# b0 rows ahead of the turned v, and part of the softplus moved from VectorE to GpSimd

## The chip, the cores and the metric

The kernel runs on one core of a Trainium2 chip. The metric is the device time of one execution in microseconds, as the median of several runs. The core has five engines with a queue each, which work through their instructions in order and meet only at semaphores: TensorE (PE in the profile; its weight loads are shown as PEld), VectorE (DVE), ScalarE (ACT), GpSimd (POOL) and SyncE (SP), which here only issues DMAs.

## The reference, cut to what matters

The input x is four images of 32 x 32 positions with 64 channels, in float32. Three blocks follow one another, each added to its input.

The first is a convolution with a selective scan. x is group-normalized; a 3 x 3 depthwise convolution over 128 inner channels and a silu give xa; a second projection gives z. For each position a step size is made:

```
delta = softplus(dts @ w_dt + b_dt)          # dts, B and C from xa @ w_xproj
h = h * exp(delta * A) + (delta * u) * B     # over 1024 positions, 16 states, in 4 directions
y = sum over states of h * C,  plus u * D
```

The four directions are added, normalized over the channels, multiplied by silu(z) and projected back to 64 channels. The second block is an attention of each image over its own 1024 positions, without weights: softmax(n @ n^T) @ n with n the layer norm of the result so far. The third is a mixture of eight experts with the best two chosen by a router.

The softplus is computed as max(v, 0) + log(1 + e) with e = exp(-|v|). Since 1 + e is rounded, the kernel takes the rounding error (1 + e) - 1 - e from the logarithm: this is the correction of which the change speaks.

## The kernel before, in words

One program without a planner: each engine's queue is written out by hand as a sequence of calls of small helpers, and the order of the work is the order in these queues. All four images' fronts (normalization, convolution, xa and z) are made first. After that the images go through a loop of steps. Step b runs the attention and the experts of image b and, beside them, the scan, the projection and the keys of image b + 1, and it prepares image b + 2. Two steps run in a loop with all of this (`more` is true: they prepare the images with the indices 2 and 3, the third and the fourth), one more step has no image left to prepare, and a tail does the attention and the experts of the last image.

What the change touches, in the order of a step:

- **softplus of image b + 2.** ScalarE makes e (L391) and 1 + e in `sp_a` (L393, in `softplus_exp`). VectorE makes (1 + e) - 1 - e in `sp_a` (L1083, `softplus_low`). ScalarE makes log(1 + e) in `sp_ln` (L396, `softplus_log`). VectorE takes the error from it (L1092, `softplus_ln`) and, in `softplus`, adds max(v, 0) to get `delta` (L1099), then a flag (`marg` and `dead`, L1103 and L1104), which tells whether all states but the first die out.
- **b0 rows.** `b0_rows` on TensorE (L685, with the matmuls at L581) makes the first state's row of B, spread over all channels, in the PSUM tile pA. VectorE multiplies it with delta (`db`, L1108 in `scan_inputs`) and makes the scans' four inputs from that (`forward_inputs`, L1121 to L1126).
- **keys of image b + 1.** VectorE makes x2, the first block's result (L1199, `norm1`), and from it the layer norm (L1230 to L1245; `ln_v` is L1236) in the tile v1. TensorE turns v1 into the PSUM tile pB (L788, `keys`). ScalarE copies the high halves of the keys as float16 (L449 and L451), VectorE makes the low halves (L1255).
- **scores and attention.** TensorE makes the scores of image b + 1 (L802 and L803) in units of 128 x 512; ScalarE makes their exponentials (L458); TensorE multiplies them with v (L812). In between, in TensorE's queue, stand the count of dead channels (L697, which waits for `dead`), and two units later the sums (L704 and L705, which wait for `db` and for GpSimd's product). VectorE runs the scans meanwhile (L1140 to L1154) and then reads the attention's output (`attended`, from L1261).
- **GpSimd.** In the loop it has a single instruction an image, the product of the B and C rows of 16 states (L302, `state_products`), which waits for x2 of the image and for the copies of the rows by ScalarE (L400 and L401).
- **gated tokens.** VectorE makes eight tiles of gated tokens (L1307), TensorE turns each (L847), ScalarE copies each (L481), and the experts' matmuls follow (L863). The projection of image b + 1 (L772 on TensorE, its copy L438 on ScalarE, turned at L780) stands among them.

Before the loop, TensorE turns v1 of image 0 after the last front and makes the b0 rows of image 1 after that (L919 to L921).

Of the kernel before, what the change touches and what calls it, by code (L numbers as in the profile page):

```python
# [12 lines left out]
ALU = mybir.AluOpType  # L13
ACT = mybir.ActivationFunctionType
AX = mybir.AxisListType

B, H, W, C = 4, 32, 32, 64
# [16 lines left out]
def hybrid_block(nc, x, w_in, conv_w, conv_b, w_xproj, w_dt, b_dt, A_log, D_param, ln_w, ln_b, w_out,  # L34
# [4 lines left out]
    with ExitStack() as ctx:  # L39
# [63 lines left out]
        def big(name):  # L103
# [76 lines left out]
            moe_made half_done x_done stored  # L180
            x_turned q_turned g_turned live_delta live_w live_bc live_decay live_vec live_clear live_sum norm_vec
            cw_loaded ones_made cw_spread high_by_vector first_abs first_exp first_log first_one""".split()
# [92 lines left out]
        def _(pool):  # L275
# [29 lines left out]
            state_products(0)  # L305
            with pool.Fori(0, B - 1) as b:
                pool.wait_ge(s["x2_vec"], b + 1)
                state_products(b + 1)


        @block.scalar
        def _(act):
# [76 lines left out]
            def softplus_exp(b):  # L389
                act.wait_ge(s["softplus_parts"], 4 * b - 3)  # L390
                act.activation(sp_exp[:], sp_abs[:], ACT.Exp, scale=-1.0).then_inc(s["softplus_parts"], 1)  # L391
                act.wait_ge(s["softplus_parts"], 4 * b - 2)
                act.activation(sp_a[:], sp_exp[:], ACT.Copy, bias=1.0).then_inc(s["softplus_parts"], 1)  # L393

            def softplus_log(b):
# [130 lines left out]
            def step(b, more):  # L526
# [24 lines left out]
                if more:  # L551
                    states(b + 2, pA)
                gated_tokens(b, 2, 4)
                projected(b + 1)
                gated_tokens(b, 4, J)
# [22 lines left out]
        def _(pe):  # L578
# [339 lines left out]
            front(B - 1)  # L918
            keys(0)  # L919
            pe.wait_ge(s["c_copied"], 2)  # L920
            b0_rows(1, pA)  # L921
            pe.wait_ge(s["front_read"], 4 * B)

            def step(b, more):
# [38 lines left out]
                experts(b, 0)  # L963
                experts(b, 1)
                keys(b + 1)
                experts_tokens(b, 0)
                experts_tokens(b, 1)
                if more:
                    pe.wait_ge(s["c_copied"], b + 3)
                    b0_rows(b + 2, pA)  # L970

# [26 lines left out]
        def _(dve):  # L998
# [343 lines left out]
            def step(b, more):  # L1342
# [5 lines left out]
                inner_norm(b + 1)  # L1348
                gated_tokens(b, (6, 7))
                if more:  # L1350
                    softplus_low(b + 2)
                norm1(b + 1)
                if more:
                    softplus_ln(b + 2)
                keys(b + 1)
                finished(b)
# [37 lines left out]
```

## Time and profile before

| | us |
|---|---|
| median of 3 runs | 305.23 |
| the three runs | 302.16, 305.23, 305.82 |
| the profiled execution, whole | 303.01 |
| its span, first to last instruction | 301.3 |
| TensorE busy | 271.3 (90%) |
| VectorE busy | 227.8 (76%) |
| ScalarE busy | 190.4 (63%) |
| GpSimd busy | 16.6 (5%) |

The profile is of one execution. Busy time is the time in which an engine's instructions ran; a timeline lists them in order of time with the start and the length of each group; an entry in brackets at a line's end is the time that the engine sat idle before it, and the engine, tile and line that released it. No bracket means that it followed the instruction before it on its engine. Starts of neighbours on one engine can lie up to about 0.1 us before the end of the one ahead.

### The profile page before, as it was taken

Reading aid. Unit: us, or ns where it says so; the run is one execution under the profiler, and the core shown is the slowest. Engines: PE = TensorE matmul, PEld = TensorE weight load, DVE = VectorE, ACT = ScalarE, POOL = GpSimd, SP = SyncE. Lnnn points to the kernel's source line nnn. Section 1 sums busy time; section 2 is a strip of 40 time slices with the busy share of each in tenths; the row PEclk is TensorE's granted clock in tenths of the full one; section 3 lists DMA queues with packets and bytes.
Section 4 is the critical chain, followed back from the end, with each engine's and each line's share of the span. In section 5 each row is a group of like instructions: output and inputs, shape, how many; then the busy total and the mean of one; then the engine's idle time right before and its main releaser. Section 6 shows DMA issues by size and latency. Waiting matters only on the chain.

```text
span 301.3 us, 3843 instructions
## 1 busy us (share of the span) xinstructions
PE 271.3 (90%) x1151; PEld 125.2 (42%) x1151; DVE 227.8 (76%) x507; ACT 190.4 (63%) x336; POOL 16.6 (5%) x22
## 2 busy tenths in 40 slices
PE   7999979698979999988999998899998879898896
PEld 6544433233432246455222454642235355223563
DVE  2653999973579997889999999899999868106561
ACT  2537999966595776884658499655772744661161
POOL 8100300000200000011000000300000000000000
PEclk9799999999999999899999999999999879999899
DMA  3300000000000000000000000000000000000000
GB/s 91 96 0 2 1 0 0 1 2 0 1 0 2 0 0 1 1 2 0 36 0 0 0 0 0 0 35 0 2 0 3 0 0 0 36 0 2 2 0 35
DMA packets 3530, 2.65 MB, mean 9 GB/s; under 512 B 2229, under 2 KB 2617, under 8 KB 3514
## 3 DMA queue, kind: packets, MB, share of 16 engines
q1 hardware_dynamic: 3514, 2.45, 2.7%
q8 instruction: 8, 0.13, 0.2%
q14 instruction: 8, 0.07, 0.1%
HBM read 1.40 MB, written 1.05 MB: 8 GB/s over the span
## 4 chain that ended last, share of the span: by engine, by line
PE 39%; DVE 37%; issue 12%; ACT 10%; DVEq 1%; POOL 0%; ACTq 0%; POOLq 0%
PE pC L812 5%; PE pC L649 4%; PE pB L772 3%; PE pB L755 3%; PE pD L847 3%; PE pD L802 2%; PE pB L736 2%; DVE xpad L1307 2%; PE pC L660 2%; DVE hs L1141 2%; DVE ln_p L1230 2%; PE pD L803 2%; PE pC L837 2%; DVE hs L1140 2%; PE pA L881 2%
## 5 line engine op out<-in xcount | busy, mean ns | idle before, releaser
L458 ACT ACTIVATE probs<-pD 128x512 f32<-128x512 f32 x64 | 37.6, 594 | 29.1 <-PE pD L803 28.7
L812 PE MATMUL pC<-probs,v 128*64 128x512 f32 x128 | 34.5, 616 | 0.9 <-issue 0.5
L802 PE MATMUL pD<-keys_hl 128*128 128x512 f16 x64 | 24.6, 384 | 3.2 <-ACT probs L458 2.6
L803 PE MATMUL pD<-keys_lh,keys_hl 128*128 128x512 f16 x64 | 24.3, 379 | 0.0
L649 PE MATMUL pC<-xpad,wconv_pair 128*128 128x512 f32 x48 | 22.1, 610 | 0.4 <-DVE wconv_last L1053 0.2
L847 PE MATMUL pD<-ident,xpad 128*128 128x128 f32 x128 | 18.6, 285 | 2.5 <-DVE xpad L1307 1.2
L1307 DVE TENSOR_TENSOR xpad<-xpad,gate 128x512 f32<-128x512 f32 x32 | 19.9, 685 | 0.1
L481 ACT ACTIVATE probs<-pD 128x512 f32<-128x512 f32 x32 | 17.5, 595 | 2.5 <-PE pD L847 2.5
L302 POOL TENSOR_TENSOR bcp_t<-hs 16x1024 f32<-16x1024 f32 x4 | 9.4, 2358 | 175.1 <-DVE x L1199 110.6
L802 PEld LDWEIGHTS pD<-keys_hl 128*128 128x128 f16 x64 | 6.2, 97 | 30.9 <-ACT probs L458 21.4
L847 PEld LDWEIGHTS pD<-ident,xpad 128*128 128x128 f32 x128 | 14.3, 145 | 9.1 <-issue 8.2
L736 PE MATMUL pB<-hs,center 128*128 128x512 f32 x32 | 15.5, 605 | 1.6 <-DVE hs L1153 1.6
L863 PE MATMUL pC<-probs,expert 128*64 128x256 f32 x128 | 14.7, 382 | 0.0
L649 PEld LDWEIGHTS pC<-xpad,wconv_pair 128*128 128x128 f32 x48 | 9.2, 197 | 11.9 <-issue 10.4
L812 PEld LDWEIGHTS pC<-probs,v 128*64 128x64 f32 x128 | 6.6, 134 | 16.1 <-issue 16.1
L458 ACT ACTIVATION_READ_ACCUMULATOR probs<-pD 128x1 f32 x64 | 12.7, 198 | 0.0
L772 PE MATMUL pB<-q,wout 128*64 128x256 f32 x32 | 8.2, 643 | 3.9 <-DVE q L1194 3.9
L660 PE MATMUL pC<-xpad,wconv_last 64*128 64x512 f32 x48 | 11.7, 610 | 0.0
L1261 DVE TENSOR_REDUCE o_d<-o_s 128x8 f32<-128x16 f32 x4 | 0.7, 164 | 14.4 <-ACT probs L458 14.4
L863 PEld LDWEIGHTS pC<-probs,expert 128*64 128x64 f32 x128 | 8.8, 137 | 4.7 <-issue 0.7
L442 ACT ACTIVATE ln_l<-ln_v 128x8 f32<-128x8 f32 x8 | 1.7, 208 | 14.2 <-DVE ln_v L1236 14.2
L736 PEld LDWEIGHTS pB<-hs,center 128*128 128x128 f32 x32 | 5.7, 189 | 10.6 <-issue 8.2
(240 smaller groups left out, 579.1 us busy)
## 6 DMA issues: line engine op xcount, KB each, us to landing
x_tok<-in_x_dram SPq DMA_DIRECT2D x4, 256.0 KB, 2.9
out_dram<-x SPq DMA_DIRECT2D x3, 256.0 KB, 2.1
out_dram<-x SPq DMA_DIRECT2D x2, 128.0 KB, 1.7
w_in<-in_L_conv_w_in_dram SPq DMA_DIRECT2D x2, 64.0 KB
expert<-in_L_ffn_expert_w_dram SPq DMA_DIRECT2D x2, 64.0 KB
bias_blk<-in_L_ffn_expert_b_dram SPq DMA_DIRECT2D x8, 2.0 KB
wout<-in_L_conv_w_out_dram SPq DMA_DIRECT2D x1, 32.0 KB
wxp<-in_L_conv_w_xproj_dram SPq DMA_DIRECT2D x1, 18.0 KB
```

What stands on the lines that cost most here:

```text
L458: act.activation(probs[:, m, half(hh)], pD[:, half(u % 2)], ACT.Exp, scale=KEY_SCALE ** -2, accum_out=o_s[:, m, hh:hh + 1]).then_inc(s["pr ...
L481: act.activation(xgT[:, :, j * P:j * P + P], pD[:, half(j % 2)].rearrange("d (t p) -> d t p", p=P), ACT.Copy).then_inc(s["xgT_ready"], 1)
L649: pe.matmul(pC[:, half(hh)], wconv_pair[:, dy, :], image_rows(slice(0, P), b, hh, dy, 0), start=dy == 0, stop=False)
L660: last = pe.matmul(pC[:, half(hh)], wconv_last[part[hh], dy, :], image_rows(part[hh], b, hh, dy, 2 - hh), start=False, stop=dy == 2)
L736: last = pe.matmul(pB[:, half(hh)], center[:], views[k][:, hh * H // 2:(hh + 1) * H // 2, :], start=first, stop=False)
L772: last = pe.matmul(dst[:, :, ps], wout[:], slots[:, hh * J // 2:(hh + 1) * J // 2, ps], start=True, stop=True)
L802: pe.matmul(bank, own, keys_hl[:, half(hh)], start=True, stop=False)
L803: pe.matmul(bank, own, keys_lh[:, half(hh)], start=False, stop=True).then_inc(s["sc_made"], 1)
L812: last = pe.matmul(pC[hh * C:hh * C + C, 0:HALF], v1[:, m, 0:C], probs[:, m, half(hh)], start=m == 0, stop=m == J - 1)
L847: last = pe.transpose(pD[:, j % 2 * HALF + t * P:j % 2 * HALF + t * P + P], xg[j % (J // 2)][:, t * P:t * P + P], ident[:])
L863: last = pe.matmul(pC[k * C:k * C + C, hh * HALF:hh * HALF + 2 * P], expert[:, t, :], xgT[:, t, first * P:(first + 2) * P], start=t == 0, ...
L1307: dve.tensor_tensor(xg[j % len(xg)].rearrange("p (e c) -> p e c", e=E), n3[:, j:j + 1, :].to_broadcast([P, E, C]), gate[:, j, :].unsqueeze ...
```

## The change

Three edits.

- TensorE makes the b0 rows of image b + 2 ahead of the turned v of image b + 1 (and, before the loop, the b0 rows of image 1 ahead of the turned v of image 0). They stood behind the turned v and, in the loop, behind the experts' turned tokens.
- For the images with the indices 2 and 3, (1 + e) - 1 - e is split: ScalarE takes 1 from 1 + e (`take_one`, a copy with bias -1 in place, between the fourth gated token and the projection's copy), and GpSimd subtracts e, after x2 of the image before. GpSimd's product of the states of the same image comes after this and waits, besides, for the first high half of the keys. VectorE's `softplus_low` for these images is gone.
- VectorE's `softplus_ln` for these images, with a wait for GpSimd's subtraction, moves from the place between the layer norm and the keys to the place behind the keys.

```diff
             pool.wait_ge(s["delta_ready"], 1)
             state_products(0)
-            with pool.Fori(0, B - 1) as b:
-                pool.wait_ge(s["x2_vec"], b + 1)
-                state_products(b + 1)
+            pool.wait_ge(s["x2_vec"], 1)
+            state_products(1)
+            with pool.Fori(0, B - 2) as b:
+                pool.wait_ge(s["one_taken"], b + 1)
+                pool.wait_ge(s["x2_vec"], b + 2)
+                pool.wait_ge(s["bcp_ready"], b + 2)
+                pool.tensor_tensor(sp_a[:], sp_a[:], sp_exp[:], ALU.subtract).then_inc(s["scan_vec"], 1)
+                pool.wait_ge(s["scan_vec"], SCAN_VEC * (b + 2) + 1)
+                pool.wait_ge(s["keys_high"], 4 * b + 5)
+                state_products(b + 2)
...
+            def take_one(b):
+                act.wait_ge(s["softplus_parts"], 4 * b - 1)
+                act.activation(sp_a[:], sp_a[:], ACT.Copy, bias=-1.0).then_inc(s["one_taken"], 1)
...
                 gated_tokens(b, 2, 4)
+                if more:
+                    take_one(b + 2)
                 projected(b + 1)
...
             front(B - 1)
-            keys(0)
             pe.wait_ge(s["c_copied"], 2)
             b0_rows(1, pA)
+            keys(0)
...
                 experts(b, 1)
+                if more:
+                    pe.wait_ge(s["c_copied"], b + 3)
+                    b0_rows(b + 2, pA)
                 keys(b + 1)
                 experts_tokens(b, 0)
                 experts_tokens(b, 1)
-                if more:
-                    pe.wait_ge(s["c_copied"], b + 3)
-                    b0_rows(b + 2, pA)
...
                 gated_tokens(b, (6, 7))
+                norm1(b + 1)
+                keys(b + 1)
                 if more:
-                    softplus_low(b + 2)
-                norm1(b + 1)
-                if more:
+                    dve.wait_ge(s["scan_vec"], SCAN_VEC * (b + 2) + 1)
+                    dve.sem_inc(s["dve_seen"], 1)
                     softplus_ln(b + 2)
-                keys(b + 1)
                 finished(b)
```

## Rows read from the trace of the kernel before

**Rows 1.** The page, busy us, share of the span and instructions of each engine.

```profile
PE 271.3 (90%) x1151; PEld 125.2 (42%) x1151; DVE 227.8 (76%) x507; ACT 190.4 (63%) x336; POOL 16.6 (5%) x22
```

**Rows 2.** Timeline, VectorE, first pass: start, length, instruction, count, idle before it.

```profile
131.39 1.22 DVE L1083 SCALAR_TENSOR_TENSOR sp_a<-sp_a,sp_exp 128x1024 f32<-128x1024 f32 x1
133.48 0.69 DVE L1199 TENSOR_TENSOR x<-x_tok,pB 128x512 f32<-128x512 f32 x1 [0.87 <-PE pB L780]
...
139.25 1.22 DVE L1092 SCALAR_TENSOR_TENSOR sp_ln<-sp_ln,sp_a 128x1024 f32<-128x1024 f32 x1
140.59 0.68 DVE L1255 SCALAR_TENSOR_TENSOR keys_lh<-pB,keys_hl 64x512 f16<-64x512 f32 x1
...
144.14 1.22 DVE L1099 CUSTOM_DVE_ANT_0 delta<-sp_ln,sp_pos 128x1024 f32<-128x1024 f32 x1
...
145.65 0.15 DVE L1104 TENSOR_SCALAR dead<-marg 128x1 f32<-128x1 f32 x1
```

**Rows 3.** Timeline, ScalarE, first pass.

```profile
123.65 1.06 ACT L393 ACTIVATE sp_a<-sp_exp 128x1024 f32<-128x1024 f32 x1
124.61 1.25 ACT L428 ACTIVATE q<-pA,eps_c 128x512 f32<-128x512 f32 x2
...
131.83 0.60 ACT L438 ACTIVATE pT<-pB 128x512 f32<-128x512 f32 x1 [0.64 <-PE pB L772]
...
139.54 0.59 ACT L449 ACTIVATE keys_hl<-pB 64x512 f16<-64x512 f32 x1 [1.27 <-PE pB L788]
```

**Rows 4.** Timeline, TensorE, first pass.

```profile
138.88 1.23 PE L788 MATMUL pB<-ident,v 128*128 128x128 f32 x8 [1.03 <-DVE v L1245]
...
142.48 1.88 PE L581 MATMUL pA<-xa,w_b 128*128 x4
144.20 0.38 PE L802 MATMUL pD<-keys_hl 128*128 128x512 f16 x1
...
146.59 0.28 PE L697 MATMUL pB<-dead,mean_d 128*128 128x1 f32 x2
```

**Rows 5.** Timeline, three engines, ahead of the loop.

```profile
82.56 1.09 PE L788 MATMUL pB<-ident,v 128*128 128x128 f32 x8
...
83.91 0.59 ACT L449 ACTIVATE keys_hl<-pB 64x512 f16<-64x512 f32 x1
...
86.00 0.39 PE L802 MATMUL pD<-keys_hl 128*128 128x512 f16 x1 [0.63 <-DVE keys_hl L1255]
...
87.41 1.22 DVE L1108 TENSOR_TENSOR db<-delta,pA 128x1024 f32<-128x1024 f32 x1
```

**Rows 6.** Timeline, end of the attention of image 1, TensorE and VectorE.

```profile
164.75 0.60 PE L821 MATMUL pC<-ident,xpad 128*128 128x128 f32 x4
...
166.82 0.16 DVE L1261 TENSOR_REDUCE o_d<-o_s 128x8 f32<-128x16 f32 x1
```

**Rows 7.** Windows: from:to, length, busy us of PE, PEld, DVE, ACT, POOL, granted clock, DMA.

```profile
144.20:167.00 22.80, 21.58 (x85) 6.74 (x84) 22.37 (x23) 15.45 (x37) 0.00 (x0) 1.00 0.03 12
121.00:123.00 2.00, 2.00 (x4) 0.90 (x3) 0.96 (x7) 1.02 (x3) 0.00 (x0) 0.50 0.00 0
```

**Rows 8.** Timeline, GpSimd's instructions, and VectorE's ln_v with and without one beside it.

```profile
1.27 0.29 POOL L278 TENSOR_SCALAR_AFFINE_SELECT ident<-ident 128x128 f32<-128x128 f32 x1 [0.24 <-POOL ident L276]
7.38 0.29 POOL L294 TENSOR_SCALAR_AFFINE_SELECT rest<-rest 16x128 f32<-16x128 f32 x1
134.33 2.36 POOL L302 TENSOR_TENSOR bcp_t<-hs 16x1024 f32<-16x1024 f32 x1 [56.78 <-DVE x L1199]
136.13 0.58 DVE L1236 TENSOR_SCALAR ln_v<-ln_mv 128x8 f32<-128x8 f32 x1
249.76 0.17 DVE L1236 TENSOR_SCALAR ln_v<-ln_mv 128x8 f32<-128x8 f32 x1
```

**Rows 9.** Timeline, TensorE, the same four matmuls in the first and second pass.

```profile
119.01 2.93 PE L755 MATMUL pB<-q,center 128*128 128x512 f32 x4
176.17 1.98 PE L755 MATMUL pB<-q,center 128*128 128x512 f32 x4
```

More of the change, by code:

```diff
@@ L180, in hybrid_block @@
             moe_made half_done x_done stored
-            x_turned q_turned g_turned live_delta live_w live_bc live_decay live_vec live_clear live_sum norm_vec
+            x_turned q_turned g_turned live_delta live_w live_bc live_decay live_vec live_clear live_sum norm_vec one_taken
             cw_loaded ones_made cw_spread high_by_vector first_abs first_exp first_log first_one""".split()
```

## The prediction

> **What bounds the kernel now.** I read the page's busy times first. TensorE is the busiest engine, at 90% [rows 1], but that is an average over stages with different limits, so the next view is the timeline of one pass of the image loop, engine by engine. There are two full passes; the second repeats the first's spacing, so I work on the first and count twice.
>
> From the x2 sum of image 2 VectorE has next to nothing idle until the attention of image 1 is read [rows 2, 6]. In the stretch from the first score to the last scan it is busy 22.37 of 22.80 us [rows 7]. TensorE looks as busy there (21.58), but it has turned the attention's output by 164.75 + 0.60 = 165.35 us, and VectorE comes to its attention sums only at 166.82, with no idle time shown ahead of them [rows 6]. So TensorE and ScalarE have 1.5 us of slack in the attention stage and VectorE's queue sets its end. What is put into VectorE's queue there is paid in full; what leaves TensorE there gives nothing while VectorE is late.
>
> Ahead of that stage the limit is another: VectorE makes v, TensorE turns it, ScalarE copies the high halves of the keys, VectorE makes the low halves. In this relay VectorE has holes: 0.87 us ahead of x2 [rows 2], and the time from the end of v to the first high half, into which the logarithm's correction (L1092) falls now.
>
> **The change part by part, for one pass.**
>
> *(1+e)-1-e off VectorE.* L1083 takes 1.22 us [rows 2], but the instruction behind it then waits 0.87 us for TensorE's turned projection. Taking L1083 away lengthens that wait and brings x2 no earlier: gain 0. Its cover is that wait.
>
> *take_one on ScalarE.* Another copy of 128x1024: 1.06 us alone, and 0.96 from its start to the next instruction's in the row nearest to it [rows 3]. It stands ahead of the copy of the projection (L438), ahead of which ScalarE now idles 0.64 us. That copy would start at 131.19 + 1.06 = 132.25 instead of 131.83, or at 132.05 if take_one overlaps its forerunner by the same 0.1 and keeps the pace of 0.96. Bounds 0 and 0.4 us; I take 0.2, from the nearest row. All that follows in ScalarE's queue (the projection, four gated copies, the logarithm) is later by that, and so are TensorE's turned projection, x2 on VectorE, and the experts' matmuls, which follow the gated copies.
>
> *The subtraction on GpSimd.* It is released by x2, as the state product was, and takes the product's place. GpSimd's product has 16 partitions and takes 2.36 us; the subtraction has 128. The same select on 128 and on 16 partitions took 0.29 us both times [rows 8], so I take 2.36. The ends: 0.3 us, the shortest select of these rows, and 8 times 2.36 = 18.9 us, if groups of 16 partitions went in turn. The product already holds VectorE: ln_v, 0.17 us when GpSimd is idle, took 0.58 and ended at 136.71, GpSimd at 136.69 [rows 8]. With equal length that stays as it is: 0. A shorter one would free ln_v by up to 0.41, but the turned v waits for b0_rows (below), so that gains nothing either.
> The Trainium skill's GPSIMD Engine Reference, section Engine selection, speaks against such a move: elementwise work of two inputs is to stay on VectorE, GpSimd being about twice as slow. The trace agrees on the ratio, 2.36 against 1.22. By that rule alone the pass would lose the difference of 1.14 us, the sum 2.3 more; by the rows it loses nothing, as VectorE waits there for a product of the same length anyway.
>
> *The state product behind the subtraction.* It waits for the first high half of the keys, about 141.0, and ends by 143.5. TensorE's sums of it stand in its queue behind the count, which is at 146.59 even before the change [rows 4]. Cover 3 us; without it TensorE would stall by the excess. No DMA is moved and SP's queue is untouched.
>
> *b0_rows ahead of the turned v.* Four matmuls hold TensorE from 142.48 to the next start at 144.20, 1.72 us [rows 4]. Their new place is the 1.03 us that TensorE idles ahead of the transposes of v. They don't fit: 1.72 - 1.03 = 0.69, and the experts ahead of them are 0.2 later, so the transposes start 0.9 us later, at 139.78. The x2 delay hides in this, since TensorE and no longer v is late.
> The first high half was ready at 139.54 + 0.59 = 140.13 [rows 3], now 141.03. VectorE took it only at 140.59, as the correction held it, so its keys move by 0.44. TensorE wins its 1.72 back later: the scores start 144.20 - 142.48 = 1.72 earlier and 0.9 later, 0.8 to the good, at 143.4.
>
> *The correction behind the keys.* It leaves a hole (whose gain of 0.46 is already in the 0.44 above) and enters VectorE's full queue. Start to next start 1.34 us with its completion [rows 2]; bounds 1.12, its length less the usual overlap of 0.1, and 1.34. I take 1.34. Behind it are queued the finished sums, delta, the dead flag, db, the scan's inputs and the scans, all on VectorE. So delta moves from 144.14 to 145.9, 1.78 us. The dead flag follows, 145.80 to 147.6; TensorE's count waits for it, arriving at about 145.8. TensorE then runs 1.0 us later than before, which is less than VectorE's 1.78: VectorE still ends last. GpSimd must be through ahead of the correction, which it is by 137.
>
> *Ahead of the loop.* Here v has long been there: TensorE starts turning it at 82.56 the moment it is free, and ScalarE copies at 83.91 right behind other work [rows 5]. With b0_rows first the turn starts at 84.28 and the copy 0.66 later (139.54 - 138.88) at 84.94: 1.03 us later. VectorE doesn't want the b0 rows before the keys are done, at 87.41 [rows 5], and they were there before. Nothing is gained for the 1.03; keys, table load, scores and db all shift.
>
> **Sum.** 1.03 + 2 x (0.44 + 1.34) = 4.6 us slower. The profiled execution took 303.01 us (span 301.3): 307.6. The three runs shown have their median at 305.23, 2.2 above it, which would give 309.8. I put the forecast between, 308.7. 4.6 us are 1.5%; 2%, 6.1 us, is about what a measurement of this kernel tells from no change. The terms' low ends (no delay by take_one, correction 1.12) give 1.03 + 2 x (0.24 + 1.12) = 3.8, their high ends (take_one 0.4) 1.03 + 2 x (0.64 + 1.34) = 5.0. TensorE's granted clock comes on top: 0.50 at 121 to 123 [rows 7], and the same four matmuls took 2.93 us there and 1.98 in the second pass [rows 9], so about 1 us either way by luck. With runs from 302.16 to 305.82 the likeliest case's own range is 305 to 312.
>
> **Rivals.**
> *The attention stage is paced by TensorE and ScalarE (not slower).* For it: TensorE's 90%. Then VectorE's 1.34 is hidden, and a pass gains the 0.8 by which scores start earlier: 1.03 - 1.64 = -0.6, 302.4, or 304.6 by the median. Against it: the order of ends in [rows 6], and the count's wait for the dead flag, which VectorE itself makes later. It decides if VectorE has over 1.3 us idle before the attention sums that I don't see. Chance 0.12.
>
> *The granted clock falls (slower by over 2%).* The change gives TensorE pauses of nearly 2 us ahead of the count and 0.63 + 1.03 = 1.7 ahead of the first scores [rows 5]. At half the granted clock its work in the stage costs twice. TensorE's slack becomes 1.5 + 0.8 = 2.3 us, so a slow stretch decides once it has cost more than that; one with 4 us of doubled work gives 1.7 us a pass, 3.4 in all: 311.0, or 313.2 by the median. For it: [rows 7, 9] show the low level in this kernel. Against: a granted 1.00 over the whole present stage, which has idle time too. Chance 0.17.
>
> *The subtraction is longer than the product (slower by over 2%).* ln_v then waits for it, v with it. 0.7 us of that hides behind b0_rows, the rest is paid. At twice the product, 4.7 us, it is 1.7 a pass: 311.0. It passes 2% from a length of about 3.8 us. The Trainium skill's SBUF — State Buffer, section Who interferes with whom, states the mechanism: the port pair shared by the two engines is held for a whole instruction, which ln_v in [rows 8] agrees with. Against: the equal selects. Chance 0.04.
>
> **How the numbers follow.** Forecast 0.67, rivals 0.12, 0.17 and 0.04. Low end 303.5 leaves out the faster half of the first rival; high end 313 takes in most of the two others. Slower by over 2%: the last two rivals (0.21) and the upper edge of the likeliest case, 0.06. Faster by over 2% needs -6 us, which no case has: 0.03. Within 2%: 0.70.
>
> **What would show it.** Right: the turned v (L788) about 0.9 us later behind the experts with no idle time ahead of it; VectorE idle some 1.5 us before the first keys; the correction after the last of them at full length; TensorE idle over 1 us before the count; no idle time ahead of the attention sums; GpSimd's new line at 2.36 us with ln_v still about 0.58. Wrong: idle time on VectorE ahead of the attention sums, so that its delay was absorbed; a GpSimd line far from 2.36; a changed granted clock in the attention stage.

## The result and the profile after

The changed kernel took 309.8 us, median of 10 runs (306.87 to 311.98), against 304.5 us for the kernel before, median of 10 (302.09 to 308.12): ratio 1.016, 95% interval 1.0108 to 1.0211. Ratios, here and below, leave out runs that fell into a slower state of the chip, and so are not quite the quotients of the medians. The forecast was 308.7. The profiled execution took 307.53 us with a span of 305.8, 4.5 us over the span before.

The busy times alone would not give that away. From the page of the kernel after (busy us, share of the span, instructions):

```profile
PE 271.6 (89%) x1151; PEld 123.6 (40%) x1151; DVE 225.4 (74%) x505; ACT 191.6 (63%) x338; POOL 21.2 (7%) x24
```

VectorE does 2.4 us less than in [rows 1] (two subtractions of 1.22 us gone), and the kernel is slower. What changed is when VectorE works. Its timeline in the first pass, kernel after; columns as in [rows 2]:

```profile
132.93 0.69 DVE L1212 TENSOR_TENSOR x<-x_tok,pB 128x512 f32<-128x512 f32 x1 [2.07 <-PE pB L793]
...
135.59 0.50 DVE L1249 TENSOR_SCALAR ln_v<-ln_mv 128x8 f32<-128x8 f32 x1
...
140.33 0.68 DVE L1268 SCALAR_TENSOR_TENSOR keys_lh<-pB,keys_hl 64x512 f16<-64x512 f32 x1 [1.61 <-ACT keys_hl L460]
...
143.21 1.23 DVE L1105 SCALAR_TENSOR_TENSOR sp_ln<-sp_ln,sp_a 128x1024 f32<-128x1024 f32 x1
144.64 0.75 DVE L1330 TENSOR_TENSOR x<-x,pC 128x256 f32<-128x256 f32 x2 [0.21 <-DVE sp_ln L1105]
145.31 1.22 DVE L1112 CUSTOM_DVE_ANT_0 delta<-sp_ln,sp_pos 128x1024 f32<-128x1024 f32 x1
146.82 0.15 DVE L1117 TENSOR_SCALAR dead<-marg 128x1 f32<-128x1 f32 x1
...
167.80 0.16 DVE L1274 TENSOR_REDUCE o_d<-o_s 128x8 f32<-128x16 f32 x1
```

Two holes have grown: 2.07 us ahead of x2 where 0.87 stood, and 1.61 us ahead of the first keys where the correction stood. The correction itself (L1105) now lies behind the keys, where the queue is full: the next instruction starts 1.43 us after it. The attention sums (L1274) have no idle time ahead of them, as before. Absolute times shift with what the clock did earlier, so from here I read distances within one stage. From x2 to delta: 12.38 us, before 10.66 [rows 2]. From x2 to the attention sums: 34.87, before 33.34 [rows 2, 6].

TensorE in the same stretch, kernel after:

```profile
129.14 2.04 PE L785 MATMUL pB<-q,wout 128*64 128x256 f32 x8 [0.98 <-DVE q L1207]
...
137.25 1.98 PE L594 MATMUL pA<-xa,w_b 128*128 x4
139.07 1.04 PE L801 MATMUL pB<-ident,v 128*128 128x128 f32 x8
...
142.48 0.38 PE L815 MATMUL pD<-keys_hl 128*128 128x512 f16 x1
...
147.10 0.38 PE L710 MATMUL pB<-dead,mean_d 128*128 128x1 f32 x2 [2.07 <-DVE dead L1117]
...
152.96 0.69 PE L717 MATMUL pA<-hs,first_row 16*128 16x512 f32 x1
...
166.71 0.60 PE L834 MATMUL pC<-ident,xpad 128*128 128x128 f32 x4
```

The b0 rows (L594) stand ahead of the turned v (L801), which has no idle time left ahead of it where [rows 4] show 1.03. The scores (L815) come earlier, and TensorE then sits idle 2.07 us for the dead flag that VectorE makes late. It ends the attention at 167.31 us, still ahead of VectorE's 167.80. The distance is 0.5 us here where [rows 6] gave 1.5, since the granted clock fell behind the pause. The second pass, after an equal pause of 2.00 us that ends at 206.89, kept full speed, and TensorE ends 2.2 us ahead there (225.50 against 227.74). Two windows of the kernel after, one behind each pause; columns as in [rows 7]:

```profile
147.00:152.00 5.00, 4.89 (x15) 1.23 (x15) 4.82 (x8) 2.09 (x5) 0.00 (x0) 0.66 0.03 13
206.00:211.00 5.00, 4.11 (x18) 1.31 (x18) 4.74 (x11) 2.58 (x6) 0.00 (x0) 1.00 0.13 52
```

ScalarE and GpSimd, kernel after:

```profile
130.46 1.06 ACT L404 ACTIVATE sp_a<-sp_a 128x1024 f32<-128x1024 f32 x1
131.41 0.60 ACT L449 ACTIVATE pT<-pB 128x512 f32<-128x512 f32 x1
...
133.70 2.37 POOL L312 TENSOR_TENSOR sp_a<-sp_a,sp_exp 128x1024 f32<-128x1024 f32 x1 [56.84 <-DVE x L1212]
```

And ahead of the loop, three engines, against [rows 5]:

```profile
81.81 1.98 PE L594 MATMUL pA<-xa,w_b 128*128 128x512 f32 x4
83.63 1.04 PE L801 MATMUL pB<-ident,v 128*128 128x128 f32 x8
84.26 0.59 ACT L460 ACTIVATE keys_hl<-pB 64x512 f16<-64x512 f32 x1 [0.98 <-PE pB L801]
86.35 0.39 PE L815 MATMUL pD<-keys_hl 128*128 128x512 f16 x1 [1.69 <-DVE keys_hl L1268]
87.77 1.22 DVE L1121 TENSOR_TENSOR db<-delta,pA 128x1024 f32<-128x1024 f32 x1
```

From x2 of image 0 to its first keys on VectorE it is 11.77 us, before 10.65: 1.12 more.

**What is fixed and what the clock did.** The three distances add up: 1.12 + 1.53 + 1.70 (x2 to the attention sums, 34.87 less 33.34 in the first pass and 34.95 less 33.25 in the second) = 4.35 us. Besides, x2 comes 0.06 us later after the start of TensorE's projection in each pass (3.79 against 3.73), which makes 4.5. Each run also carries TensorE's mean granted clock. Over the 51 runs of the kernel before that went into the ratios of the experiments, a straight line through time against clock falls 1.60 us for each 0.01 of clock and leaves a scatter of 0.54 us. Their means are 303.93 us and 0.9643; those of 10 runs of the kernel after are 308.87 us and 0.9620. Of the 4.94 us between the means, 0.0023 of clock accounts for 0.4, and 4.6 remain (standard error 0.4), which is what the distances give within its error. The split is rough: it takes the clock as something that happens to a kernel, though a kernel's own pauses take part in it (below).

### The profile page after: what moved, and what is told of

The parts are those of the page before. It is cut to its first block, busy times and chain, and to the rows that moved or that the text cites. A ratio compares the mean times of both kernels' runs of the same rounds, so it can differ in the third digit from the quotient of the medians.

```text
span 305.8 us, 3852 instructions
## 1 busy us (share of the span) xinstructions
PE 271.6 (89%) x1151; PEld 123.6 (40%) x1151; DVE 225.4 (74%) x505; ACT 191.6 (63%) x338; POOL 21.2 (7%) x24
## 4 chain that ended last, share of the span: by engine, by line
PE 53%; DVE 20%; ACT 17%; issue 8%; DVEq 1%; ACTq 0%; POOL 0%; POOLq 0%
PE pC L825 7%; PE pB L749 4%; PE pA L594 4%; PE pD L815 4%; PE pC L876 4%; PE pC L662 3%; PE pD L860 3%; PE pD L816 3%; PE pB L768 3%; PE pB L785 3%; DVE xpad L1320 3%; PE pC L850 3%; PE pC L673 2%; ACT db L379 2%; PE pA L894 2%
## 5 line engine op out<-in xcount | busy, mean ns | idle before, releaser
L825 PE MATMUL pC<-probs,v 128*64 128x512 f32 x128 | 35.3, 628 | 0.5 <-issue 0.3
L815 PE MATMUL pD<-keys_hl 128*128 128x512 f16 x64 | 25.1, 391 | 4.3 <-ACT probs L469 2.6
L662 PE MATMUL pC<-xpad,wconv_pair 128*128 128x512 f32 x48 | 21.4, 595 | 0.9 <-DVE wconv_last L1066 0.7
L815 PEld LDWEIGHTS pD<-keys_hl 128*128 128x128 f16 x64 | 6.3, 98 | 31.7 <-ACT probs L469 20.3
L1268 DVE SCALAR_TENSOR_TENSOR keys_lh<-pB,keys_hl 64x512 f16<-64x512 f32 x8 | 5.5, 683 | 9.6 <-ACT keys_hl L460 9.5
L312 POOL TENSOR_TENSOR sp_a<-sp_a,sp_exp 128x1024 f32<-128x1024 f32 x2 | 4.7, 2374 | 107.6 <-DVE x L1212 107.6
L1274 DVE TENSOR_REDUCE o_d<-o_s 128x8 f32<-128x16 f32 x4 | 0.7, 165 | 14.4 <-ACT probs L469 14.4
L1212 DVE TENSOR_TENSOR x<-x_tok,pB 128x512 f32<-128x512 f32 x4 | 2.8, 688 | 10.9 <-PE pB L793 10.9
```

What stands on the lines that cost most here:

```text
L662: pe.matmul(pC[:, half(hh)], wconv_pair[:, dy, :], image_rows(slice(0, P), b, hh, dy, 0), start=dy == 0, stop=False)
L815: pe.matmul(bank, own, keys_hl[:, half(hh)], start=True, stop=False)
L825: last = pe.matmul(pC[hh * C:hh * C + C, 0:HALF], v1[:, m, 0:C], probs[:, m, half(hh)], start=m == 0, stop=m == J - 1)
```

## The experiments

My theory: the change lengthens a relay (the b0 rows ahead of the turned v, before the loop and in it) and moves 1.2 us of VectorE work from a hole into the full part of its queue, while its GpSimd part costs nothing. Rivals: the clock, lowered by TensorE's new pauses, makes the time; or GpSimd does, by holding VectorE. The distances below are starts on VectorE, in us, each from one profile (two passes where two numbers stand).

| kernel | x2 to keys, image 0 | x2 to keys | x2 to delta | x2 to attention sums |
|---|---|---|---|---|
| before | 10.65 | 7.11, 7.12 | 10.66, 10.68 | 33.34, 33.25 |
| after | 11.77 | 7.40, 7.39 | 12.38, 12.38 | 34.87, 34.95 |
| only_b0_before_loop | 11.76 | 7.11, 7.12 | 10.66, 10.67 | 33.34, 33.24 |
| only_b0_in_loop | 10.65 | 7.36, 7.36 | 10.91, 10.91 | 33.58, 33.48 |
| only_correction_behind | 10.65 | 6.69, 6.69 | 11.67, 11.67 | 34.34, 34.24 |
| only_gpsimd | 10.65 | 7.04, 7.05 | 10.59, 10.60 | 33.09, 33.18 |
| after_correction_ahead | 11.76 | 7.39, 7.39 | 10.94, 10.95 | 33.43, 33.52 |
| after_two_undone | 10.65 | 7.39, 7.39 | 10.94, 10.94 | 33.44, 33.52 |
| after_count_later | 11.76 | 7.39, 7.39 | 12.37, 12.38 | 34.87, 34.95 |
| after_count_later_2 | 11.77 | 7.40, 7.40 | 12.38, 12.38 | 34.88, 34.96 |
| after_second_look | 11.77 | 7.39, 7.39 | 12.37, 12.37 | 34.86, 34.94 |
| product_early | 10.65 | 6.71, 6.71 | 10.26, 10.26 | 32.93, 32.83 |
| correction_on_gpsimd | 10.65 | 6.28, 6.28 | 9.83, 9.83 | 32.33, 32.40 |
| delta_in_hole | 10.66 | 6.97, 6.98 | 5.36, 5.37 | 31.44, 31.52 |

**only_b0_before_loop.** The kernel before with this alone:

```diff
-            keys(0)
             pe.wait_ge(s["c_copied"], 2)
             b0_rows(1, pA)
+            keys(0)
```

> The kernel before with one edit: ahead of the loop the b0 rows of image 1 stand before the turned v of image 0. Theory (three terms add up: 1.0 us ahead of the loop, 0.44 and 1.34 us in each of two passes): the turned v waits for four matmuls, so from x2 of image 0 to the first low half of its keys it is 10.65 + 1.0 = 11.7 us, nothing behind wins it back, and the time is 1.0 us above the kernel before, 0.3%. Rival (TensorE gets its 1.7 us back in the first scores): the same 1.0 us later keys, but x2 of image 1 no later, time unchanged.

The median was 307.18 us (4 runs, 303.9 to 310.24) against 305.24; so few, scattered runs give no interval, and the time decides nothing. The keys of image 0 came 1.11 us later and nothing else in the table moved. Nothing gives that back, since nobody wants the b0 rows there before the keys are done. Outside the table one more distance grew: x2 of image 0 to its attention sums took 36.19 us against 34.34, that is 0.74 more than the 1.11, with a granted clock of 0.79 from 88 to 96 us, where the kernel before had 1.00.

**only_b0_in_loop.** The kernel before with the other move of TensorE alone:

```diff
+                if more:
+                    pe.wait_ge(s["c_copied"], b + 3)
+                    b0_rows(b + 2, pA)
                 keys(b + 1)
                 experts_tokens(b, 0)
                 experts_tokens(b, 1)
-                if more:
-                    pe.wait_ge(s["c_copied"], b + 3)
-                    b0_rows(b + 2, pA)
```

> The kernel before with one edit: in the loop the b0 rows stand before the turned v; the correction stays ahead of the keys and nothing is on GpSimd. Theory (VectorE's queue sets the end of the attention stage): transposes 0.7 us later, the low halves of the keys only 0.26 later since the correction held them before; from x2 to delta 10.66 + 0.26 = 10.9 us; the 1.0 us that the scores start earlier is worth nothing; time +0.5 us, 0.2%. Rival (TensorE and ScalarE pace the stage): each pass gains the 1.0 us, time -2.0 us, 0.7% faster.

306.6 us (4 runs, 303.18 to 308.15) against 305.24, no interval; the time decides nothing here either. VectorE's timeline of this kernel, where x2 stands at 133.38:

```profile
139.16 1.22 DVE L1092 SCALAR_TENSOR_TENSOR sp_ln<-sp_ln,sp_a 128x1024 f32<-128x1024 f32 x1
140.74 0.68 DVE L1255 SCALAR_TENSOR_TENSOR keys_lh<-pB,keys_hl 64x512 f16<-64x512 f32 x1 [0.36 <-ACT keys_hl L449]
```

The keys are 0.25 us later, and so is all behind them. The turned v is late by more than that, but the correction ahead of the keys (L1092) fills most of the wait: only 0.36 us shows as idle.

**only_correction_behind.** The kernel before with its VectorE order changed:

```diff
                 norm1(b + 1)
+                keys(b + 1)
                 if more:
                     softplus_ln(b + 2)
-                keys(b + 1)
```

> The kernel before with one edit: the correction of the logarithm on VectorE stands behind the keys; (1+e)-1-e stays on VectorE and the b0 rows stay last. Theory: keys 0.43 us earlier as nothing holds them, then 1.34 us of correction in a full queue: from x2 to delta 10.66 + 0.9 = 11.6 us, attention sums later by as much, time +1.8 us, 0.6%. Rival (VectorE has slack in the stage): delta as late as that but the attention sums no later than the earlier keys allow, time -0.9 to 0 us.

306.99 us, ratio 1.0065 (1.0022 to 1.0108). VectorE's timeline of this kernel:

```profile
134.88 0.69 DVE L1199 TENSOR_TENSOR x<-x_tok,pB 128x512 f32<-128x512 f32 x1 [0.87 <-PE pB L780]
...
141.57 0.68 DVE L1255 SCALAR_TENSOR_TENSOR keys_lh<-pB,keys_hl 64x512 f16<-64x512 f32 x1 [0.83 <-ACT keys_hl L449]
...
144.45 1.23 DVE L1092 SCALAR_TENSOR_TENSOR sp_ln<-sp_ln,sp_a 128x1024 f32<-128x1024 f32 x1
...
146.55 1.22 DVE L1099 CUSTOM_DVE_ANT_0 delta<-sp_ln,sp_pos 128x1024 f32<-128x1024 f32 x1
```

The keys win 0.42 us and leave a hole of 0.83; the correction behind them costs its whole length, and delta is 1.00 us later in each pass, with the attention sums 1.00 and 0.99 later. Alone the two edits cost 0.25 and 1.00 us a pass; the kernel after, which has both and the GpSimd part, loses 1.72. The 0.46 or so over their sum is the cover: with the correction ahead of the keys, part of the late relay is hidden behind it; take the correction away and the delay is bare. It is about the 0.42 that the keys win when the correction leaves them alone and that a late relay takes back.

**only_gpsimd.** The kernel after with both moves of TensorE undone and the correction, with its wait for GpSimd, ahead of the keys again:

```diff
                 norm1(b + 1)
-                keys(b + 1)
                 if more:
                     dve.wait_ge(s["scan_vec"], SCAN_VEC * (b + 2) + 1)
                     dve.sem_inc(s["dve_seen"], 1)
                     softplus_ln(b + 2)
+                keys(b + 1)
```

> The changed kernel with the TensorE edits undone and the correction back ahead of the keys, so that only the subtraction on GpSimd, the copy with bias -1 on ScalarE and the later state product are left. Theory: the subtraction takes 2.37 us as the product did and holds ln_v to about 0.5 us; the ScalarE copy delays x2 by 0.1 to 0.2; from x2 to delta 10.66 us as before; time 0 to +0.4 us. Rival (GpSimd's work costs VectorE): ln_v or the correction is held for longer, from x2 to delta 11 us or more, and most of the 1.6% shows here.

305.26 us, ratio 0.9997 (0.9948 to 1.0045). GpSimd's line and the instruction of VectorE beside it:

```profile
134.26 2.36 POOL L312 TENSOR_TENSOR sp_a<-sp_a,sp_exp 128x1024 f32<-128x1024 f32 x1 [56.96 <-DVE x L1212]
...
136.15 0.51 DVE L1249 TENSOR_SCALAR ln_v<-ln_mv 128x8 f32<-128x8 f32 x1
```

The GpSimd part is free within this interval, and delta even comes 0.07 us earlier after x2; its instruction is as long as the product that it displaces. The Trainium skill's GPSIMD Engine Reference, section Engine selection, has GpSimd about twice as slow for such work; 2.36 against 1.22 us agrees. Yet the time did not move, because the instruction was twice as long in a place where nothing waited for it longer than before.

**after_correction_ahead.** The kernel after with the VectorE order of the edit just shown, its TensorE moves kept.

> The changed kernel with one edit: the correction stands ahead of the keys again, so that the b0 rows, the GpSimd part and the order ahead of the loop stay as changed. Theory: the b0 rows make the hole between v and the first high half 1.6 us long, the correction fits into it; keys at 7.4 us from x2 as in the changed kernel, delta at 12.38 - 1.34 = 11.0 us from x2; time 2.7 us below the changed kernel, so +0.6% against the kernel before. Rival (the late turned v is the main cost, the correction's place little): delta stays near 12 us from x2, time +1.3% or more.

307.82 us, ratio 1.0159 (1.0066 to 1.0253), 4 runs. VectorE's timeline:

```profile
135.71 0.69 DVE L1212 TENSOR_TENSOR x<-x_tok,pB 128x512 f32<-128x512 f32 x1 [2.08 <-PE pB L793]
...
141.42 1.22 DVE L1105 SCALAR_TENSOR_TENSOR sp_ln<-sp_ln,sp_a 128x1024 f32<-128x1024 f32 x1
143.10 0.68 DVE L1268 SCALAR_TENSOR_TENSOR keys_lh<-pB,keys_hl 64x512 f16<-64x512 f32 x1 [0.47 <-ACT keys_hl L460]
...
146.65 1.22 DVE L1112 CUSTOM_DVE_ANT_0 delta<-sp_ln,sp_pos 128x1024 f32<-128x1024 f32 x1
```

The distances do what the theory says: delta comes 1.43 us earlier than in the kernel after while the keys stay where they were, so moving the correction costs 1.43 a pass in this surrounding. The time does not show it, and lies where the rival had put it: the distances leave 1.1 + 0.1 + 0.3 = 1.5 us over the kernel before, 0.5%, just under the interval. In the profiled execution the stage of image 0 added 0.7 us more: the granted clock was 0.79 from 88 to 96, and x2 to the attention sums of image 0 took 36.19 us against 35.45 in the kernel after. With this it is 2.2 us, 0.7%, which the interval holds. As a time the run stays inconclusive.

**after_two_undone.** The kernel after with the correction ahead of the keys and, besides, the order ahead of the loop undone:

```diff
+            keys(0)
             pe.wait_ge(s["c_copied"], 2)
             b0_rows(1, pA)
-            keys(0)
```

> The changed kernel with two edits undone at once: ahead of the loop the turned v of image 0 comes first again, and the correction stands ahead of the keys. What is left of the change is the b0 rows ahead of the turned v in the loop and the GpSimd part. Theory: from x2 to delta 10.95 us in both passes and 10.65 us from x2 of image 0 to its keys; of the 4.6 us of the change 0.5 us are left, so +0.2% against the kernel before, inside +-0.5 points. Rival (something in the change is not in the three terms): +0.8% or more stays.

304.58 us, ratio 1.0022 (0.9982 to 1.0061). With two of the edits gone, what is left of the change (GpSimd, and the b0 rows earlier in the loop) cannot be told from the kernel before; its distances give 0.1 and 0.27 us. So nearly the whole loss lies in the two edits undone here.

**after_count_later and after_count_later_2**, against the rival that the clock behind the pause makes the time. In the first, the count stands one unit of scores later in TensorE's queue, so that TensorE has work until the flag comes:

```diff
-                    if m == 0:
+                    if m == 1:
                         count(b + 1, True)
```

> The changed kernel with one edit: TensorE's count of dead channels stands one unit later in the attention, so that TensorE has a unit of attention and two scores to do while VectorE makes the dead flag. Theory (VectorE sets the end of the stage): TensorE's pause of 2.0 us ahead of the count shrinks to under 1 us in both passes, but from x2 to the attention sums it stays 34.9 us; time as the changed kernel's, +1.6%, within 0.3 points. Rival (the pause lowers the granted clock and that costs the time): a granted 1.00 in the stage, the first pass's next x2 about 1 us earlier, time +1.0% or less.

313.52 us, ratio 1.0335 (1.0234 to 1.0437): slower than the kernel after, which no theory had, and by a side effect. In image 0's stage VectorE now waits for the count (VectorE's timeline of this kernel):

```profile
89.32 1.23 DVE L1134 TENSOR_TENSOR bu<-db,xa 128x1024 f32<-128x1024 f32 x1
95.01 0.16 DVE L1143 TENSOR_SCALAR all_dead<-pB 128x1 f32<-128x1 f32 x1 [4.47 <-PE pB L710]
```

L1143 makes a flag from the count, and the rest of VectorE's stage stands behind it. The window from 88 to 96 us had a granted clock of 0.57 besides, which stretched the unit that the count now follows. In the two passes the distances are those of the kernel after (table), as the theory has it. The second kernel moves the count only in the two stages of the passes, with TensorE's loop written out:

```diff
-                    if m == 0:
+                    if m == (1 if b else 0):
                         count(b + 1, True)
...
-            with pe.Fori(0, B - 2) as b:
+            for b in range(B - 2):
                 step(b, True)
```

> The changed kernel; TensorE's loop is written out so that the count of dead channels stays first for image 1, whose flag is long there, and stands one unit later for images 2 and 3 alone. It mends the run before, where the later count held VectorE 4.5 us in the stage of image 0. Theory (VectorE sets the end of the stage, the pause of 2.0 us costs only what the granted clock makes of it): TensorE's pause shrinks to about 0.6 us, a granted 1.00 in both stages, from x2 to the attention sums still 34.9 us; time +1.2 to +1.6% against the kernel before. Rival (the pause itself holds the pass up): from x2 to the sums 34 us or less, time below +1.0%.

312.86 us, 4 runs, ratio 1.0214 (1.0121 to 1.0308). TensorE's longest pause in the two stages is now 0.51 and 0.50 us, ahead of the first unit of attention (150.20 and 209.35). Two windows around it:

```profile
148.00:153.00 5.00, 4.05 (x19) 1.36 (x18) 4.58 (x9) 4.07 (x12) 0.00 (x0) 1.00 0.14 54
207.00:212.00 5.00, 4.06 (x20) 1.35 (x18) 4.62 (x8) 4.07 (x11) 0.00 (x0) 1.00 0.15 56
```

With the pause cut to 0.5 us the clock stays at 1.00 in both stages, and the distances are those of the kernel after to 0.01 us (34.88 and 34.96). So the clock there does not make the 1.53 and 1.70; VectorE does. The time is no better than that of the kernel after and missed the theory's +1.2 to +1.6%. The profiled execution took 313.31 us, with a span 5.8 us over that of the kernel after, and lost them outside the two stages. The largest part, 3.2 us, lies between the attention sums of image 0 and the next x2 (27.53 against 24.35), where the clock was 0.79 from 120 to 128, behind 0.57 from 88 to 96 in image 0's stage; the kernel after had 1.00 in both windows. Another 1.8 us lie ahead of the last x2 (25.72 against 23.90, clock 0.80 and 0.93). The second profile of the kernel after itself (after_second_look, below) shows the same, 27.58, so the later count need not be the reason. Whether the written-out loop has a part in it was not tested.

**product_early.** The kernel before, with GpSimd's product released by VectorE's (1 + e) - 1 - e and no longer by x2, so that it runs earlier:

```diff
-            with pool.Fori(0, B - 1) as b:
-                pool.wait_ge(s["x2_vec"], b + 1)
-                state_products(b + 1)
+            pool.wait_ge(s["x2_vec"], 1)
+            state_products(1)
+            with pool.Fori(0, B - 2) as b:
+                pool.wait_ge(s["scan_vec"], SCAN_VEC * (b + 2) + 1)
+                state_products(b + 2)
```

> The kernel before with one edit, none of the change: GpSimd's state product of the third and fourth image is released by the end of (1+e)-1-e on VectorE, 0.9 us ahead of x2, instead of by x2. Theory (GpSimd's product holds ln_v, and ln_v is on the path): ln_v takes 0.17 instead of 0.58 us; from x2 to delta 10.66 - 0.41 = 10.25 us; time -0.8 us, -0.3%. Rival (VectorE waits there for ScalarE's logarithm of ln_v or for the turned v anyway): ln_v 0.17 us but delta no earlier, time unchanged.

302.56 us, ratio 0.9957 (0.9906 to 1.0009). GpSimd's line and ln_v of this kernel:

```profile
132.68 2.37 POOL L302 TENSOR_TENSOR bcp_t<-hs 16x1024 f32<-16x1024 f32 x1 [55.01 <-DVE sp_a L1085]
...
136.03 0.17 DVE L1238 TENSOR_SCALAR ln_v<-ln_mv 128x8 f32<-128x8 f32 x1
```

The product ends at 135.05, ahead of ln_v, which takes 0.17 us instead of 0.58; keys, delta and attention sums all come 0.4 us earlier in each pass. So GpSimd's instruction did hold VectorE in both kernels. A rule that fits this is in the Trainium skill's SBUF — State Buffer, section Who interferes with whom (the shared port pair is held for a whole instruction). The trace agrees: 0.58 and 0.17 us for the same small instruction, with and without the product beside it.

**correction_on_gpsimd.** The kernel product_early, with the correction on GpSimd behind v and gone from VectorE. GpSimd's subtraction leaves out the max of the logarithm with 0 that VectorE's instruction takes in the same step:

```diff
                 state_products(b + 2)
+                pool.wait_ge(s["bcp_ready"], b + 3)
+                pool.wait_ge(s["softplus_parts"], 4 * b + 8)
+                pool.wait_ge(s["v1_ready"], 2 * b + 4)
+                pool.tensor_tensor(sp_ln[:], sp_ln[:], sp_a[:], ALU.subtract).then_inc(s["scan_vec"], 1)
...
                 norm1(b + 1)
-                if more:
-                    softplus_ln(b + 2)
                 keys(b + 1)
...
                 if more:
+                    dve.wait_ge(s["scan_vec"], SCAN_VEC * (b + 2) + 2)
                     softplus(b + 2)
```

> product_early and one more edit: for the third and fourth image GpSimd takes the rounding error from the logarithm, between the end of v and delta, so that VectorE's correction is gone from both places; (1+e)-1-e stays on VectorE, the b0 rows stay last. The max of the logarithm with 0 is left out there. Theory: the keys are no longer held by the correction (0.43) and ln_v not by the product (0.41): from x2 to delta 10.66 - 0.84 = 9.8 us; GpSimd's 2.4 us lie beside keys that VectorE makes from one SBUF operand and are not on the path; time -1.7 us, -0.55%. Rival (a long GpSimd instruction holds the two-operand work of VectorE): delta waits for GpSimd, 10.3 us or more from x2, time no better than product_early.

302.3 us, ratio 0.9953 (0.9906 to 1.0000). The correction takes 2.35 us on GpSimd, and keys and delta come 0.43 us earlier than in product_early. That is all that taking the correction off VectorE is worth in its old place, though it is 1.22 us long: the rest of it lay in the hole. Taken out of its new place it is worth all of its 1.43, as after_correction_ahead shows.

**delta_in_hole.** If a hole ahead of x2 costs nothing, VectorE work should go into it. The kernel before, with ScalarE's logarithm ahead of the gated copies, VectorE's correction ahead of x2 and delta right behind v, and the product released by the correction:

```diff
                 inner_exp(b + 1)
+                if more:
+                    softplus_log(b + 2)
                 gate_columns(b)
...
                     softplus_low(b + 2)
+                    softplus_ln(b + 2)
                 norm1(b + 1)
                 if more:
-                    softplus_ln(b + 2)
+                    softplus(b + 2)
                 keys(b + 1)
...
                 if more:
-                    softplus(b + 2)
                     scan_inputs(b + 2, pA)
```

> From the kernel before, none of the change: for the third and fourth image ScalarE makes the logarithm right behind the exponentials of the inner norm, VectorE takes the correction right behind (1+e)-1-e, ahead of x2, and makes delta and the dead flag between the layer norm and the keys; GpSimd's product is released by the correction. Theory (VectorE's queue sets the end of the stage, its holes ahead of it are free): x2 0.3 us later, ln_v 0.17 us, delta 5.4 us from x2, keys 7.2 us, and what leaves the full queue (1.75 us) brings the attention sums to 31.7 to 32.2 us from x2, where TensorE's attention becomes as late; time -2.2 us, -0.7%. Rival (the holes are no longer free once the keys wait for delta): the scores start later by what delta takes, the sums 33 us or more from x2, no gain.

300.89 us, ratio 0.9906 (0.9870 to 0.9942): faster than both kernels. VectorE's timeline:

```profile
133.31 1.22 DVE L1094 SCALAR_TENSOR_TENSOR sp_ln<-sp_ln,sp_a 128x1024 f32<-128x1024 f32 x1
134.69 0.69 DVE L1201 TENSOR_TENSOR x<-x_tok,pB 128x512 f32<-128x512 f32 x1
...
140.05 1.22 DVE L1101 CUSTOM_DVE_ANT_0 delta<-sp_ln,sp_pos 128x1024 f32<-128x1024 f32 x1
141.66 0.68 DVE L1257 SCALAR_TENSOR_TENSOR keys_lh<-pB,keys_hl 64x512 f16<-64x512 f32 x1
```

No bracket stands at x2, nor at the keys: both holes are filled. The attention sums come 1.9 and 1.7 us earlier after x2. x2 itself comes 4.27 us after the start of the projection on TensorE, where the kernel before takes 3.73, so the gain is 3.6 less 1.1, 2.5 us in two passes; the ratio gives 2.9. Of the 2.5, 0.8 is the earlier product, as product_early shows alone, and 1.7 the filled holes. The next step would find TensorE: its turned output ends at 166.15 us, and VectorE begins the attention sums at 166.13.

**after_second_look.** The kernel after once more, for what the clock does behind the pauses.

> The changed kernel once more, for a second profile of it. In the first, the granted clock fell to half behind the pause of 2.07 us in one of the two stages (0.66 from 147 to 152 us) and stayed at 1.00 behind the pause of 2.00 us in the other. Theory (the fall is no fixed consequence of the pause; what the change costs is in VectorE's queue): from x2 to delta 12.38 us and from x2 to the sums 34.9 us in both passes again, whatever the clock does; time 306.5 to 312 us. Rival (the pause brings the fall): a low granted clock behind the pause in the same stage or in both, and the pass with it longer by 1 us or more from the sums to the next x2.

309.8 us against 301.59 for the kernel before, one run of each, from which no ratio follows. The pauses ahead of the count are 2.07 and 1.99 us again; the windows behind them, and one in image 0's stage:

```profile
151.00:154.00 3.00, 2.34 (x12) 0.85 (x12) 2.78 (x7) 1.52 (x2) 0.00 (x0) 1.00 0.23 90
212.00:215.00 3.00, 3.00 (x10) 0.73 (x8) 2.97 (x6) 1.38 (x4) 0.00 (x0) 0.50 0.00 0
88.00:96.00 8.00, 6.64 (x18) 2.08 (x18) 7.21 (x10) 5.66 (x14) 0.00 (x0) 0.57 0.00 0
```

This time it is the second pass that falls to the lower of the two levels (0.50 of 2.4 GHz, which is 1.2), and the first that does not. From count to sums TensorE takes 5.86 us in the stage that fell and 4.27 in the other, in both profiles of the kernel after, and VectorE's distance is 34.9 in all four: a fall of this size is hidden. In image 0's stage the first profile of the kernel after had 1.00 from 88 to 96. There the fall is not hidden: with 0.57, x2 to the attention sums takes 36.20 us instead of 35.45, and VectorE then waits for TensorE's output of the attention:

```profile
111.86 0.69 DVE L1277 TENSOR_TENSOR x<-pC,o_r 128x512 f32<-128x512 f32 x1 [1.54 <-PE pC L834]
```

The next x2 comes 27.58 us after those sums, where the first profile had 24.35.

## Why the prediction held, and which steps missed

- **What bounds the kernel: held.** VectorE set the end of the attention; its 1.43 us of moved work reached the attention sums without loss (after against after_correction_ahead, 1.44 and 1.43), and 2.07 us of idle TensorE hid none of it. Of the whole delay of delta, 1.72 and 1.70 us from x2, the sums show 1.53 and 1.70.
- **Ahead of the loop, 1.03: measured 1.12.** The b0 rows held TensorE from 81.81 to 83.63, 1.82 us, where [rows 4] had given 1.72 for the loop.
- **take_one, 0.2: too large.** ScalarE's copy of the projection did come 0.19 us later after TensorE's projection (2.27 against 2.08), but x2 only 0.06 and the experts 0.08: TensorE was still turning tiles when even the later copy was ready (131.41 + 0.60 = 132.01), and turns it at 132.15. The copy's delay was priced on ScalarE and wrongly carried on to TensorE in full.
- **b0 rows, turned v 0.9 later, keys 0.44: measured 0.80 and 0.35** after the projection's start. Both miss by the same 0.1, mostly the step above; the rows themselves held TensorE for 1.82 us here too, 0.1 longer than priced, and began up to 0.1 before the end of the instruction ahead.
- **The correction, 1.34: measured 1.43**, of which 0.21 is the wait for its own completion. The price taken was the high one of the two bounds, and still short. The errors of this and the step above cancel by luck: delta is 1.78 us later after the start of the projection, exactly the sum predicted.
- **The subtraction on GpSimd, 2.36 and free: held**, 2.37 us with ln_v at 0.50, and a ratio of 0.9997 for this part alone. The rival of a longer subtraction falls with it. The state product behind it had its cover and made nobody wait.
- **The sum, 4.6: measured 4.5** by the distances, and 4.9 between the means of the runs. The forecast's base, 304.1 us, was a guess halfway between two figures; ten runs of the kernel before have their median at 304.5.
- **Scores 0.8 earlier, TensorE's pause of 1.8 to 2, its count 1.0 later: measured 1.17 (counted from x2), 2.07 and 2.00, and 1.06.**
- **Rival 1, TensorE and ScalarE pace the stage: excluded.** There was no idle time ahead of VectorE's attention sums.
- **Rival 2, the clock: its mechanism is real, its price on average was not.** Behind the pause ahead of the count it fell in one stage of two, in a different one in each profile, and TensorE's slack took it. Ahead of the first scores the predicted pause of 1.7 was 1.69. There the window from 88 to 96 was below 1.00 in five of the six profiles with the new order ahead of the loop, and in three of the eight without it; where it fell, x2 to the attention sums of image 0 took 36.2 instead of 35.45 us (the kernel with the later count there set aside), or 34.81 instead of 34.34. It fell to 0.57 in three profiles, all with the new order, and to 0.79 in the others; in two of the three (after_second_look and after_count_later_2) the next x2 then came another 3.2 us later. So few profiles are thin evidence for the frequency. Over all runs the clock accounts for some 0.4 of the 4.9 us.
- **The interaction: held.** The prediction counted the gain of the keys (0.46) once, against the delay of the turned v. The single edits show the same size, 0.42 to 0.46 us a pass.

What stays open: how much of the low clock in image 0's stage, and of the times of after_correction_ahead and after_count_later_2 that go with it, the longer pause ahead of the first scores brings about, and how much is chance.

## What to carry to other kernels

Before moving work in an in-order queue, mark each place as a hole or as full: the same 1.22 us cost 0.43 us ahead of the keys, where most of it lay in a hole, and 1.43 us behind them; filling holes, together with an earlier release on GpSimd, gained 0.9% without removing any work. An early start on one engine is a late start for whatever it displaces; moving four matmuls ahead of the one item that a relay of three engines waits for won TensorE time that it spent idle. Price two edits on one wait together, since one of them may be the other's cover.

## What the runs showed of the hardware

- At the same places the clock fell in one execution and not in another: equal pauses of 2.0 us ahead of the count were followed by the lower level in one stage and not in the other, in two profiles of one kernel. The 51 runs of the kernel before went from 300.9 to 305.9 us, and the mean granted clock, from 0.981 down to 0.953, orders these times with a scatter of 0.5 us.
- A GpSimd instruction of two inputs took 2.36 us on 16 partitions and 2.37 on 128, for 1024 elements each.
- The wait for an instruction of VectorE's own to complete showed as 0.21 us of idle time behind the correction.
